# Attention stage: three late pairs of conditioning tiles get other places, and unit 3's weights go ahead of other loads

## The chip, the cores and the metric

The kernel runs on the 8 cores of one Trainium2 chip, and no core talks to another. Each core takes 8 of the 64 sequences and all of the weights. The time is the device time of the slowest core in microseconds (us): median 310.01 us of 3 runs (309.96 to 310.66) for the kernel before.

## The reference

Input are `x` (64 sequences, 32 tokens, 256 features) and `cond` (64 x 256). Four blocks follow each other, each added to its input: a conditioned transformer layer, a GRU over the 32 tokens, a pooled attention with norm, and 32 steps of a coupled oscillator (Runge-Kutta). The change is inside the first:

```
ada = cond @ ada_w + ada_b                    # 256 -> 6 * 256
shift1, scale1, gate1, shift2, scale2, gate2 = split(ada, 6)
x1 = ln(x) * (1 + scale1) + shift1
q, k, v = split(x1 @ qkv_w + qkv_b)           # 16 heads of 128
attn_out = softmax(q k^T * 128**-0.5) v
x = x + gate1 * (attn_out @ out_w + out_b)
x2 = ln(x) * (1 + scale2) + shift2
x = x + gate2 * (gelu(x2 @ ffn_w1 + ffn_b1) @ ffn_w2 + ffn_b2)
```

## The kernel before

Features lie on the partitions, the core's 256 tokens in the free dimension. The fp32 products of the attention are made of three matmuls each, from a high and a low part of both operands (`three`, L411). So each weight is first split: ScalarE copies the high part (`W_hi`, L846 and L852), and the low part `W_lo` is made by VectorE for the first 128 input rows (L1072, semaphore `wlo0`) and by GpSimd for the other 128 (L1557, semaphore `wlo1`).

The 16 heads are worked off in four units of four heads. For unit u TensorE projects q and k head by head (`project_qk`), makes the scores, and beside that attends with the probabilities of unit u - 1 and multiplies them with `out_w` (`attend`, `head_sum`). Each engine's list is written out by hand, in program order, and counts on semaphores to wait for the others.

Six pairs of small products make `ada` (`ada_tiles`, L424): for each of the six vectors eight matmuls of 128x128 weights on 8 columns. SCALE1 and SHIFT1 are made in the first norm, out of a first transfer of `ada_w` (512 KB, L372, semaphore `ld_ada`). GATE1, SCALE2 and SHIFT2 are made in units 1, 2 and 3 (`ADA_UNIT`, L229), GATE2 in the second norm; their columns come with a second transfer of 1,024 KB (L380, semaphore `ld_ada2`), for which TensorE waits in unit 1 (L555). VectorE adds the bias to each pair (`ada_add`, L1078). GATE1 is needed at L1213, SCALE2 and SHIFT2 in the second norm.

All loads are issued by SyncE in one queue: `x`, `cond`, the small vectors, the first part of `ada_w`, the weights of units 0, 1 and 2 with `out_w` of units 0 and 1 between them, the second part of `ada_w`, then four "late" tensors (`w_hh`, `wk`, `wo`, `coup`; L382, semaphore `ld_late`, full at 64), then `out_w` of unit 2, the weights of unit 3 (`load_unit(3)`, L384), `out_w` of unit 3, and the weights of the MLP and the GRU. `load_unit(u)` waits for u of 2 and more until the buffer is read (L356): for unit 3 `wlo0` at 5 and `wlo1` at 3, which are the last low parts of unit 1.

GpSimd's list in this stage: low parts of unit 1, splits of `out_w` for units 0 and 1 (L1501, L1508), then for unit 2

```
if u == 2:
    pool.wait_ge(ld_late, 64)
    TS(J_h[:, 0, :, :], cp[:, :, :], 1.0, None, M).then_inc(jsp, 1)
for third in range(3):
    ...
    TT(W_lo[:, s, 1, third, :], raw[:, s, 1, third, :], ...).then_inc(wlo1, 1)
```

(L1553 to L1557), then the second half of `J_h`, the splits of `ffn_w1` and of `out_w` for unit 2, and the low parts of unit 3. TensorE's `project_qk(u, 0)` begins with a wait for `wlo0` at 3u + 1 and `wlo1` at 3u - 1 (L431, L432): for unit 2 that is the second `W_lo` that GpSimd makes after this `J_h`.

Of the kernel before, what the change touches and what calls it, by code (L numbers as in the profile page):

```python
# [14 lines left out]
P = 128  # L15
# [124 lines left out]
def build(nc, xT, small, cond, ada_w, qkv_w, out_w, ffn_w1, ffn_w2, w_ih, w_hh, wk, wo, coup, out):  # L140
# [16 lines left out]
    with ctx:  # L157
# [67 lines left out]
        QB, KB, SB, OB, YB = (0, 1), (6, 7), 2, (3, 4), 5  # L225
        VB, STAT, IDLE_BANK = (QB[0], KB[0]), SB, KB[1]
        UP = (0, 1, 2)
        ADA_BANK = {SCALE1: OB[1], SHIFT1: OB[0], GATE1: SB, SCALE2: SB, SHIFT2: SB, GATE2: OB[0]}
        ADA_UNIT = {1: GATE1, 2: SCALE2, 3: SHIFT2}  # L229
        GI_BANK = {"r": 6, "z": 7, "n": 5}  # L230
        LATE_BANK = {"r": 3, "z": 4, "n": 7}

# [8 lines left out]
        def sem(name):  # L241
            return ctx.enter_context(nc.semaphore(name))

        ld_x, ld_small, ld_ada, ld_ada2, ld_ffn2, ld_ih, ld_late, stored = (sem(n) for n in (
            "ld_x", "ld_small", "ld_ada", "ld_ada2", "ld_ffn2", "ld_ih", "ld_late", "stored"))
        ld_ffn1 = [sem(f"ld_ffn1{kc}") for kc in range(KC)]
        ld_w = [[sem(f"ld_w{s}{kc}") for kc in range(KC)] for s in range(2)]
        ld_first = [sem(f"ld_first{third}") for third in range(3)]
# [100 lines left out]
        @block.sync  # L349
        def _(sp):  # L350
            def load_unit(u):
                s = u % 2
                for kc in range(KC):
                    if u >= 2:

                        sp.wait_ge(*((wlo1, 3 * (u - 2)) if kc else (wlo0, 3 * u - 4)) if u > 2 else (wsp1, 1) if kc else (wlo0, 2))  # L356
                        if u == 2:

                            sp.wait_ge(*((first_k, 1) if kc else (first_v, 1)))
                    sp.dma_start(flat(raw[:, s, kc, :, :]), qkv_w[u, :, kc, :]).then_inc(ld_w[s][kc], 16)  # L360

            def load_wo(u):
                s = u % 2
                if u >= 2:
                    sp.wait_ge(wosp, u - 1)
                sp.dma_start(flat(raw_wo[:, s, :, :]), out_w[u]).then_inc(ld_wo[s], 16)

            first = ADA_FIRST * P
            sp.dma_start(x_all[:, :, :], xT).then_inc(ld_x, 16)
            sp.dma_start(cnd[:, :, :], cond).then_inc(ld_small, 16)  # L370
            sp.dma_start(vec[:, :], small).then_inc(ld_small, 16)
            sp.dma_start(ada_sb[:, :, 0:first], ada_w[:, :, 0:first]).then_inc(ld_ada, 16)  # L372
            for third in range(3):
                own = slice(third * HU * DH, third * HU * DH + HU * DH)
                sp.dma_start(raw[:, 0, :, third, :], qkv_w[0, :, :, own]).then_inc(ld_first[third], 16)
            load_unit(1)
            load_wo(0)
            load_unit(2)
            load_wo(1)
            sp.dma_start(ada_sb[:, :, first:], ada_w[:, :, first:]).then_inc(ld_ada2, 16)  # L380
            for dst, src in ((hh, w_hh), (wk_sb, wk), (wo_sb, wo), (cp, coup)):
                sp.dma_start(dst[:, :, :], src).then_inc(ld_late, 16)  # L382
            load_wo(2)
            load_unit(3)  # L384
            load_wo(3)


            sp.dma_start(f1_raw1[:, :], ffn_w1[:, 1, :]).then_inc(ld_ffn1[1], 16)
            sp.wait_ge(wlo1, 3 * (NU - 2))
            sp.dma_start(f1_raw0[:, :], ffn_w1[:, 0, :]).then_inc(ld_ffn1[0], 16)  # L390
            sp.wait_ge(wlo0, 3 * NU - 4)
            sp.dma_start(f2_raw[:, :, :], ffn_w2).then_inc(ld_ffn2, 16)
            sp.wait_ge(fsp, KC)
            sp.dma_start(ih_raw[:, :, :], w_ih).then_inc(ld_ih, 16)
            for i, (lo, hi) in enumerate(((0, 8), (8, 16), (16, 24), (24, T - 1))):

                sp.wait_ge(rk_pool, 1 + at(hi, RK_POOL, "store"))
                sp.dma_start(out[:, lo:hi, :], flat2(xtb[:, lo:hi, :, :])).then_inc(stored, 16)
            sp.wait_ge(last_row, 1)
            sp.dma_start(out[:, T - 1:T, :], flat2(xtb[:, T - 1:T, :, :])).then_inc(stored, 16)  # L400
            sp.wait_ge(stored, 80)
# [3 lines left out]
        def _(pe):  # L405
# [71 lines left out]
            def scores(u, h):  # L477
                n = HU * u + h
                pe.wait_ge(q_ev, n + 1)
                pe.wait_ge(k_ev, n + 1)  # L480
                if h == 0 and u:
                    pe.wait_ge(ada_dn, u + 2)
                for i in range(NT):
                    for j in range(BT):
                        t = slice(i * P + j * T, i * P + j * T + T)
                        a = (i * HU + h) * T
                        r = pe.matmul(ps[j * T:j * T + T, SB, a:a + T], qk[:, h, 0, t], qk[:, h, 1, t], start=True, stop=True)
                if h == HU - 1:
                    r.then_inc(s_mm, 1)
# [54 lines left out]
            for u in range(NU):  # L544
                last_unit = u == NU - 1
                if u:
                    project_qk(u, 0)
                else:
                    project_first()
                if u >= 2:  # L550
                    head_sum(u - 2, 3)
                if u:
                    pe.wait_ge(soft, at(u - 1, SOFT, "sub"))
                    if u == 1:
                        pe.wait_ge(ld_ada2, 16)  # L555
                    ada_tiles(ADA_UNIT[u])
                project_qk(u, 1)
                scores(u, 0)
                project_qk(u, 2)
                scores(u, 1)  # L560
                if u and not last_unit:
                    attend(u - 1, 0)
                project_qk(u, 3)
                scores(u, 2)
                if last_unit:

                    attend(u - 1, 0)
                    scores(u, 3)
                    project_v(u, 0)
                    attend(u - 1, 1)  # L570
                    head_sum(u - 1, 0)
                    project_v(u, 1)
                    attend(u - 1, 2)
                    head_sum(u - 1, 1)
                    attend(u - 1, 3)
                    pe.wait_ge(k_ev, HEADS)
                    keep_busy(TAIL[0])
                    head_sum(u - 1, 2)
                    continue
                if u:  # L580
                    attend(u - 1, 1)
                    head_sum(u - 1, 0)
                project_v(u, 0)
                scores(u, 3)
                if u:
                    attend(u - 1, 2)
                    head_sum(u - 1, 1)
                project_v(u, 1)
                if u:
                    attend(u - 1, 3)  # L590
                    head_sum(u - 1, 2)
# [10 lines left out]
            keep_busy(IDLE[3])  # L602
            pe.wait_ge(gated, 4)
            stat([x_all[:, c, :] for c in range(KC)], ps[:, STAT, 0:TOK]).then_inc(ln_pe, 1)
            keep_busy(IDLE[4])
            pe.wait_ge(sqd, 2 * KC)
            stat([sq[:, c, :] for c in range(KC)], ps[:, STAT, TOK:2 * TOK]).then_inc(ln_pe, 1)
            pe.wait_ge(olo, HEADS)
# [211 lines left out]
        def _(act):  # L820
# [50 lines left out]
            def out_high(u, h):  # L871
                n = HU * u + h
                act.wait_ge(pv_mm, n + 1)
                if n >= 2:
                    act.wait_ge(y_mm, n - 1)
                act.activation(o_hi[:, n % 2, :], ps[:, OB[n % 2], 0:TOK], ACT.Identity,
                               bias=col("qkv_b", 2 * HEADS + n)).then_inc(ohi, 1)

            act.preload_act_table_set(LOG_EXP)
            act.wait_ge(consts, 1)  # L880
            norm(1)
# [159 lines left out]
        def _(dve):  # L1041
# [125 lines left out]
            for u in range(NU):  # L1167
                if u:
                    soft_sum(u - 1)
                key(u, 0)  # L1170
                if u:
                    soft_norm(u - 1)
                    ada_add(ADA_UNIT[u])
                key(u, 1)
                if u:
                    soft_turn(u - 1, range(BT))
                key(u, 2)
                if u == NU - 1:
                    key(u, 3)
                    out_low(u - 1, 0)  # L1180
                    soft_a(u)
                    soft_sum(u)
                    out_low(u - 1, 1)
                    soft_norm(u)
                    soft_turn(u, range(2))
                    value(u)
                    out_low(u - 1, 2)
                    soft_turn(u, range(2, BT))
                    out_low(u - 1, 3)
                    continue  # L1190
                weights_low(u + 1, 0)
                if u:
                    out_low(u - 1, 0)
                key(u, 3)
                weights_low(u + 1, 1)
                if u:
                    out_low(u - 1, 1)
                soft_a(u)
                if u:
                    out_low(u - 1, 2)  # L1200
                value(u)
                weights_low(u + 1, 2)
                if u:
                    out_low(u - 1, 3)
# [17 lines left out]
            for c in range(KC):  # L1222
                dve.wait_ge(cen, KC + c + 1)
                dve.wait_ge(sqd, KC + c + 1)
                modulate(c, ((SCALE2, M),))
            dve.wait_ge(rsd, 2)
            for c in range(KC):
                dve.wait_ge(modn, 3 + c + 1)
# [503 lines left out]
```

## Time and profile before

| what | value |
|---|---|
| median, 3 runs | 310.01 us |
| the profiled execution | 311.45 us |
| its span on the slowest core, core 2 | 309.5 us (page: 309.4) |
| spans of the 8 cores | 307.5 to 309.5 us |
| busy share, whole span | TensorE 78%, VectorE 72%, GpSimd 43%, ScalarE 38% |
| attention, MLP and GRU inputs | up to about 115 us, one third of the span |

The page and the timeline are of core 2. A row of the timeline gives start, duration, engine and line, operation, operands, and in brackets how long the engine was idle before it and who ended that. PEclk is the granted clock of TensorE, 1.00 for 2.4 GHz and 0.50 for 1.2 GHz. Durations of queued operations overlap a little; a distance between two starts is the better cost.

### The profile page before, as it was taken

How to read it: one execution, taken by the hardware profiler on the slowest of the kernel's cores; microseconds unless marked ns; L12 is line 12 of the kernel's file. 1: busy time of each engine (PE TensorE's matmuls, PEld its weight loads, DVE VectorE, ACT ScalarE, POOL GpSimd, SP SyncE). 2: the span in 40 equal slices, each digit the busy share in tenths (PEclk: the TensorE clock that was granted, in tenths of full speed). 3: DMA queues.
4: the chain of work that ended last, by engine and by line, in shares of the span. 5: the costliest groups of instructions: out<-in, count | busy, mean ns of one | idle time of the engine just before them, and what ended most of it. 6: DMA issues, size and time to landing. Idle time of an engine off the chain costs nothing.

```text
span 309.4 us, 11429 instructions; the slowest of 8 cores (307.5 to 309.5 us)
## 1 busy us (share of the span) xinstructions
PE 241.7 (78%) x4389; PEld 217.2 (70%) x4389; DVE 223.5 (72%) x1330; ACT 119.0 (38%) x546; POOL 132.0 (43%) x334
## 2 busy tenths in 40 slices
PE   7894799999999989988999856666666666566664
PEld 6883789898889979977888755555555555555553
DVE  3744176765655566655555369999999999999997
ACT  2653144534316565533434254333333333333331
POOL 3469478969602413223222016533333333333331
PEclk9798599999999995555555555555555555555555
DMA  5999993400000000000000000000000000000000
GB/s 119 294 313 310 325 293 106 157 3 2 0 2 0 2 0 6 2 4 3 2 4 3 1 2 3 3 2 12 3 3 3 11 3 2 4 8 5 3 3 8
DMA packets 5158, 15.72 MB, mean 51 GB/s; under 512 B 1008, under 2 KB 1392, under 8 KB 4976
## 3 DMA queue, kind: packets, MB, share of 16 engines
q1 hardware_dynamic: 5104, 15.00, 15.8%
q8 instruction: 34, 0.56, 0.8%
q14 instruction: 20, 0.16, 0.2%
HBM read 14.74 MB, written 0.26 MB: 48 GB/s over the span
## 4 chain that ended last, share of the span: by engine, by line
DVE 43%; PE 40%; DMA 7%; issue 4%; ACT 3%; POOL 1%; SPq 1%; DVEq 0%; ACTq 0%
PE ps L411 14%; PE ps L680 8%; DMA ada_sb<-ada_w 7%; DVE ps L1409 6%; DVE ps L1414 5%; DVE cubed L1423 4%; DVE th_h L1403 4%; DVE cubic L1419 4%; PE ps L697 2%; PE ps L690 2%; PE ps L503 2%; PE ps L424 2%; PE ps L650 2%; DVE s_p L1464 2%; DVE s_p L1452 2%
## 5 line engine op out<-in xcount | busy, mean ns | idle before, releaser
L800 PE MATMUL ps<-th_h,J_h 128*128 128x8 f16 x2048 | 77.7, 170 | 48.2 <-ACT th_h L1033 47.7
L800 PEld LDWEIGHTS ps<-th_h,J_h 128*128 128x128 f16 x2048 | 66.7, 105 | 59.4 <-ACT th_h L1033 58.4
L1033 ACT ACTIVATE th_h<-ps 128x16 f16<-128x16 f32 x127 | 23.4, 184 | 82.5 <-DVE ps L1409 82.4
L1423 DVE TENSOR_TENSOR_SCAN cubed<-cubic 128x64 f32<-128x64 f32 x128 | 36.3, 284 | 0.0
L680 PE MATMUL ps<-hp,hh_b 128*128 128x8 f16 x768 | 32.9, 170 | 0.4 <-DVE hp L1138 0.2
L1639 POOL TENSOR_TENSOR V__145<-Pp,Kt 128x64 f32<-128x64 f32 x32 | 10.2, 319 | 49.6 <-DVE Pp L1478 49.6
L680 PEld LDWEIGHTS ps<-hp,hh_b 128*128 128x128 f16 x768 | 27.7, 104 | 3.0 <-DVE hp L1138 0.3
L1409 DVE SCALAR_TENSOR_TENSOR ps<-ps,cubed 128x16 f32<-128x16 f32 x127 | 23.5, 185 | 1.3 <-PE ps L800 0.2
L1609 POOL TENSOR_TENSOR xtb<-xtb,terms__115 128x16 f32<-128x16 f32 x32 | 7.3, 229 | 39.8 <-DVE terms__115 L1324 39.8
L1414 DVE SCALAR_TENSOR_TENSOR ps<-ps,cubed 128x16 f32<-128x16 f32 x127 | 23.5, 185 | 0.0
L1403 DVE TENSOR_TENSOR th_h<-ps,th_h 128x16 f16<-128x16 f32 x127 | 21.8, 172 | 1.0 <-ACT ps L1035 1.0
L1035 ACT ACTIVATE ps<-ps 128x16 f32<-128x16 f32 x127 | 21.4, 168 | 0.0
L1419 DVE SCALAR_TENSOR_TENSOR cubic<-ps,cubed 128x48 f32<-128x48 f32 x96 | 20.1, 209 | 0.0
L1313 DVE TENSOR_TENSOR_SCAN ps<-chain,ps 128x48 f32<-128x48 f32 x32 | 8.4, 262 | 16.1 <-ACT chain L970 15.9
L411 PE MATMUL ps<-x_hi,W_hi 128*128 128x256 f32 x60 | 19.0, 317 | 0.1
L411 PE MATMUL ps<-x_hi,W_lo 128*128 128x256 f32 x60 | 17.7, 295 | 0.0
L411 PE MATMUL ps<-x_lo,W_hi 128*128 128x256 f32 x60 | 17.6, 293 | 0.0
L522 PE MATMUL ps<-idle 128*128 128x128 bf16 x205 | 15.4, 241 | 1.0 <-DVE idle L1045 1.0
L1089 DVE TENSOR_SCALAR qk<-ps,vec 128x256 f32<-128x256 f32 x16 | 7.8, 485 | 11.4 <-PE ps L411 10.6
L970 ACT ACTIVATE chain<-ps 128x16 f32<-128x16 f32 x32 | 6.2, 193 | 25.5 <-PE ps L680 25.5
L690 PE MATMUL ps<-hp,hh_b 128*128 128x8 f16 (+1 forms) x256 | 15.9, 180 | 0.0
L859 ACT ACTIVATE qk<-ps,vec 128x256 f32<-128x256 f32 x16 | 7.6, 473 | 21.1 <-PE ps L411 20.0
(233 smaller groups left out, 690.0 us busy)
## 6 DMA issues: line engine op xcount, KB each, us to landing
raw<-qkv_w SPq DMA_DIRECT2D x6, 768.0 KB, 12.1
raw_wo<-out_w SPq DMA_DIRECT2D x4, 512.0 KB, 11.3
raw<-qkv_w SPq DMA_DIRECT2D x3, 512.0 KB, 8.4
ada_sb<-ada_w SPq DMA_DIRECT2D x1, 1024.0 KB, 13.3
f_raw<-ffn_w SPq DMA_DIRECT2D x2, 512.0 KB, 10.2
f_raw<-ffn_w SPq DMA_DIRECT2D x1, 1024.0 KB, 5.7
hh<-w_hh SPq DMA_DIRECT2D x1, 768.0 KB, 12.9
ih_raw<-w_ih SPq DMA_DIRECT2D x1, 768.0 KB, 4.7
```

What stands on the lines that cost most here:

```text
L411: r = pe.matmul(out_, lhsT, rhs, start=first and i == 0, stop=last and i == n - 1, skip_group_check=skip)
L522: pe.matmul(ps[:, IDLE_BANK, 0:P], idle[:, :], idle[:, :], start=True, stop=True)
L680: r = pe.matmul(gate_sums[gate][:, c * B:c * B + B], hh_b[:, w_, k, ms], hp[:, part, k * B:k * B + B, 2], start=False, stop=part == 1 and ...
L690: r = pe.matmul(state_sums(t)[:, 0:n, c * B:c * B + B], hh_b[:, w_, k, ms], hp[:, 0:n, k * B:k * B + B, 2], start=False, stop=w_ == 0 and ...
L800: return pe.matmul(to[:, c * B:c * B + B], J_h[:, w_, kk, c * P:c * P + P], th_h[:, k % 2, part, kk * B:kk * B + B], start=first, stop=las ...
L1033: act.activation(th_h[:, k % 2, 0, :], before, ACT.Tanh).then_inc(rk_act, 1)
L1035: act.activation(th_ps, point, ACT.Tanh).then_inc(rk_act, 1)
L1403: inc(TT(th_h[:, k % 2, 1, :], th_ps if t or k > 1 else th[:, :], th_h[:, k % 2, 0, :], Su))
L1409: inc(STT(before, high_part, scale, wz, M, Ad))
L1414: inc(STT(point, couplings(k), scale, wz, M, Ad))
L1419: inc(STT(places(k + 1), couplings(k).unsqueeze(2).to_broadcast(shape), scale, wz.unsqueeze(2).to_broadcast(shape), M, Ad))
L1423: inc(dve.tensor_tensor_scan(flat(cubed[:, :, :]), factors(k), addends(k), 0.0, M, Ad))
```

## The change

- `ADA_UNIT` is now {2: GATE1, 3: SCALE2}; unit 1 makes no pair, and its `scores` waits for the softmax of unit 0 itself. SHIFT2 is made in the second norm, between the two `stat` products, into bank 1 beside columns not in use; 8 of the 18 idle matmuls there go. VectorE adds its bias after the multiplication with SCALE2.
- The first part of `ada_w` is issued by ScalarE at its very start, beside SyncE's queue.
- The second part is two transfers: 256 KB for GATE1 (`ld_ada2`), and 768 KB for the other three (`ld_ada3`, waited for in unit 3).
- `load_unit(3)` stands between these two. So the 768 KB and the four late tensors come behind unit 3's 1,536 KB.

```diff
-        ADA_BANK = {SCALE1: OB[1], SHIFT1: OB[0], GATE1: SB, SCALE2: SB, SHIFT2: SB, GATE2: OB[0]}
-        ADA_UNIT = {1: GATE1, 2: SCALE2, 3: SHIFT2}
+        ADA_BANK = {SCALE1: OB[1], SHIFT1: OB[0], GATE1: SB, SCALE2: SB, SHIFT2: QB[1], GATE2: OB[0]}
+        ADA_UNIT = {2: GATE1, 3: SCALE2}
...
-            sp.dma_start(ada_sb[:, :, 0:first], ada_w[:, :, 0:first]).then_inc(ld_ada, 16)
...
             load_wo(1)
-            sp.dma_start(ada_sb[:, :, first:], ada_w[:, :, first:]).then_inc(ld_ada2, 16)
+            for own in (slice(2 * P * GATE1, 2 * P * GATE1 + 2 * P), slice(2 * P * SHIFT2, 12 * P)):
+                sp.dma_start(ada_sb[:, :, own], ada_w[:, :, own]).then_inc(ld_ada2 if own.start == 2 * P * GATE1 else ld_ada3, 16)
+                if own.start == 2 * P * GATE1:
+                    load_unit(3)
             for dst, src in ((hh, w_hh), (wk_sb, wk), (wo_sb, wo), (cp, coup)):
                 sp.dma_start(dst[:, :, :], src).then_inc(ld_late, 16)
             load_wo(2)
-            load_unit(3)
             load_wo(3)
...
                 if h == 0 and u:
-                    pe.wait_ge(ada_dn, u + 2)
+                    pe.wait_ge(*((ada_dn, u + 1) if u in ADA_UNIT else (soft, at(u - 1, SOFT, "sub"))))
...
-                if u:
+                if u in ADA_UNIT:
                     pe.wait_ge(soft, at(u - 1, SOFT, "sub"))
-                    if u == 1:
-                        pe.wait_ge(ld_ada2, 16)
+                    pe.wait_ge(ld_ada2 if u == 2 else ld_ada3, 16)
                     ada_tiles(ADA_UNIT[u])
...
-            keep_busy(IDLE[4])
+            ada_tiles(SHIFT2)
+            keep_busy(IDLE[4] - 8)
             pe.wait_ge(sqd, 2 * KC)
...
+            first = ADA_FIRST * P
+            act.dma_start(ada_sb[:, :, 0:first], ada_w[:, :, 0:first]).then_inc(ld_ada, 16)
             act.preload_act_table_set(LOG_EXP)
...
                     soft_norm(u - 1)
-                    ada_add(ADA_UNIT[u])
+                    if u in ADA_UNIT:
+                        ada_add(ADA_UNIT[u])
...
                 modulate(c, ((SCALE2, M),))
+            ada_add(SHIFT2)
             dve.wait_ge(rsd, 2)
```

## Rows read from the trace of the kernel before

**Rows 1.** Chain of waits, core 2: start us, us, what
```profile
19.09 12.85 DMA ada_sb<-ada_w
...
33.92 2.76 PE ps L411 x12
```

**Rows 2.** Timeline of TensorE, core 2, units 1 to 3
```profile
32.08 1.84 PE L424 MATMUL ps<-cnd,ada_sb 128*128 128x8 f32 x8 [5.45 <-DMA ada_sb<-ada_w]
...
49.25 0.28 PE L411 MATMUL ps<-x_hi,W_hi 128*128 128x256 f32 x1
51.73 0.95 PE L424 MATMUL ps<-cnd,ada_sb 128*128 128x8 f32 x8
52.54 0.36 PE L411 MATMUL ps<-x_hi,W_hi 128*128 128x256 f32 x1
56.53 0.71 PE L503 MATMUL ps<-BD,V 128*128 128x128 f32 x4 [0.17 <-DVE BD L1127]
65.68 0.28 PE L411 MATMUL ps<-x_hi,W_hi 128*128 128x256 f32 x1
```

**Rows 3.** Stretches of core 2: ..., PEclk, DMA share, GB/s
```profile
0.00:27.30 27.30, 23.85 (x235) 19.98 (x235) 14.57 (x33) 14.26 (x28) 15.54 (x21) 1.00 0.88 251
0.00:36.36 36.36, 28.13 (x255) 24.30 (x255) 15.35 (x35) 15.53 (x31) 20.58 (x25) 0.91 0.90 269
36.36:46.24 9.88, 9.88 (x117) 8.58 (x117) 6.99 (x13) 4.18 (x10) 6.79 (x5) 0.82 0.99 313
29.00:31.00 2.00, 0.00 (x0) 0.00 (x0) 0.00 (x0) 0.00 (x0) 1.92 (x2) 0.66 1.01 343
39.00:41.00 2.00, 2.00 (x28) 1.74 (x27) 1.05 (x2) 1.33 (x4) 2.00 (x3) 0.78 0.98 322
```

**Rows 4.** Timeline of GpSimd, core 2
```profile
36.40 1.49 POOL L1554 TENSOR_SCALAR J_h<-cp 128x512 f16<-128x512 f32 x1 [3.97 <-DMA cp<-coup]
37.86 3.77 POOL L1557 TENSOR_TENSOR W_lo<-raw,W_hi 128x512 fp32r<-128x512 f32 x3
...
46.24 1.06 POOL L1501 TENSOR_SCALAR f_hi<-f_raw 128x1024 fp32r<-128x1024 f32 x1 [3.05 <-DMA f_raw<-ffn_w]
...
57.74 4.68 POOL L1557 TENSOR_TENSOR W_lo<-raw,W_hi 128x512 fp32r<-128x512 f32 x3
```

**Rows 5.** Timeline of SyncE's issue and of VectorE's last low part of unit 1
```profile
2.16 0.62 SPq L372 DMA_DIRECT2D ada_sb<-ada_w  x1
...
25.52 0.75 DVE L1072 TENSOR_TENSOR W_lo<-raw,W_hi 128x512 fp32r<-128x512 f32 x1
```

**Rows 6.** Core 1: timeline of TensorE, and the stretch in which its clock rises
```profile
32.04 1.85 PE L424 MATMUL ps<-cnd,ada_sb 128*128 128x8 f32 x8 [5.23 <-DMA ada_sb<-ada_w]
...
37.00:38.00 1.00, 1.00 (x9) 1.00 (x7) 0.94 (x3) 0.00 (x0) 1.00 (x1) 0.65 1.00 320
```

**Rows 7.** Core 6: its span and clock, and its GpSimd in the timeline
```profile
core 6: 309.4 us, clock 0.668
...
37.28 1.49 POOL L1554 TENSOR_SCALAR J_h<-cp 128x512 f16<-128x512 f32 x1 [4.61 <-DMA cp<-coup]
```

**Rows 8.** Second norm: timeline of TensorE and VectorE
```profile
92.73 1.17 PE L522 MATMUL ps<-idle 128*128 128x128 bf16 x18
93.94 0.76 DVE L1062 TENSOR_TENSOR xc<-xc,ada 128x256 f32<-128x256 f32 x2 [0.25 <-ACT sq L825]
94.19 1.13 PE L418 MATMUL ps<-sq,ones 128*128 128x256 f32 x4 [0.29 <-ACT sq L825]
96.31 0.76 DVE L1060 TENSOR_TENSOR xc<-xc,rs 128x256 f32<-128x256 f32 x2 [1.61 <-ACT rs L829]
```

**Rows 9.** First norm: timeline of TensorE and VectorE
```profile
3.83 2.04 PE L418 MATMUL ps<-x_all,ones 128*128 128x256 f32 x4
9.24 1.92 PE L424 MATMUL ps<-cnd,ada_sb 128*128 128x8 f32 x16 [0.91 <-DMA ada_sb<-ada_w]
10.39 0.36 DVE L1078 TENSOR_SCALAR ada<-ps,vec 128x8 f32<-128x8 f32 x2 [0.64 <-PE ps L424]
```

More of the change, by code:

```diff
@@ L242, in sem @@
             return ctx.enter_context(nc.semaphore(name))
-        ld_x, ld_small, ld_ada, ld_ada2, ld_ffn2, ld_ih, ld_late, stored = (sem(n) for n in (
-            "ld_x", "ld_small", "ld_ada", "ld_ada2", "ld_ffn2", "ld_ih", "ld_late", "stored"))
+        ld_x, ld_small, ld_ada, ld_ada2, ld_ada3, ld_ffn2, ld_ih, ld_late, stored = (sem(n) for n in (
+            "ld_x", "ld_small", "ld_ada", "ld_ada2", "ld_ada3", "ld_ffn2", "ld_ih", "ld_late", "stored"))
         ld_ffn1 = [sem(f"ld_ffn1{kc}") for kc in range(KC)]
```

## The prediction

> **What bounds the kernel now.** I read the chain of waits first. Up to about 115 us it runs through the transformer layer, and its longest piece there is a transfer: the second part of `ada_w`, issued at 19.09 us, lands 12.85 us later, and only then do eight small matmuls and the projections of unit 1 follow [rows 1]. TensorE's timeline shows the same from the other side: 5.45 us idle before those matmuls, from 26.63 to 32.08 us [rows 2]. The stretches show two more things. The DMA engines are full (share 0.98 to 1.01, 313 to 343 GB/s), so a transfer lands when the bytes ahead of it have moved. And TensorE's granted clock falls inside the idle time (0.66 of full in 29 to 31 us) and is back at 2.4 GHz only within 39 to 41 us [rows 3]. The last view is GpSimd's timeline: it waits 3.97 us for `coup`, the last late tensor, before it makes `J_h` and unit 2's low parts [rows 4]. Today nobody waits for those: TensorE needs the second of them at 49.25 us [rows 2], and it is ready at 40.37 (37.86 plus two thirds of 3.77).
>
> **Part 1: unit 1 without its pair.** The wait of 5.45 us and the eight matmuls (1.84 us at 1.2 GHz) go. What is late next? Unit 2 runs from its second projection at 52.54 to unit 3's first projection at 65.68 us in 13.14 us at full clock, and unit 1 has the same work between the same two places [rows 2]. It can start its second projection at 26.63, so TensorE comes to unit 2's first projection at 39.77 us instead of 49.25: 9.5 us early, if nothing else holds it. The `scores` of unit 1 now wait for the subtraction of the softmax, which VectorE has done before 26 us: nothing.
>
> **Part 2: what holds it.** Unit 2's first projection needs GpSimd's second low part, which comes after `J_h`, which needs all late tensors, and these now stand behind unit 3's weights. In the queue of before there are 9,015 KB up to and with `coup` (256 + 8 + 47 + 512, 3 x 512, 4 x 768, 2 x 512, 1,024, 768, 3 x 256). The new queue has unit 3's 1,536 KB ahead of it too: 10,551 KB. 1,536 KB are 1.57 MB, and at the 313 GB/s of the ten microseconds after 36.36 they take 5.0 us [rows 3]; I take 4.9, as single stretches reach 343. The engines must not run dry: ahead of `load_unit(3)` there are 6,711 KB = 6.87 MB, and 251 GB/s for 27.30 us are 6.85 MB [rows 3]. SyncE may issue unit 3 once VectorE's low part of unit 1 is done, at 26.27 us [rows 5], one microsecond ahead of that. So I count no gap, at worst one of 1 us.
>
> ScalarE's issue of the first part lets SyncE come to its weights 0.62 us earlier [rows 5]. I take 0.3 us off the whole stream for it, with 0 and 0.6 as ends. `J_h` then starts at 36.40 + 4.9 - 0.3 = 41.0 us. From there to the end of the second low part are 3.97 us [rows 4], so unit 2 can begin at 44.97 us, after TensorE has been idle for 44.97 - 39.77 = 5.2 us. **The stall of 5.45 us is not gone: it is one of 5.2 us, one unit later.**
>
> **Part 3: the clock after the stall.** After TensorE's return at 32.08 the low clock went on to 39.9 us (0.78 over 39 to 41 is 0.9 us of 0.50 and 1.1 us of 1.00 [rows 3]): 7.8 us. On core 1 the rise lies at 37.7 (0.65 over 37 to 38), 5.7 us after its return at 32.04 [rows 6]. With an idle time of the same length I expect the same fall, and 5.7 to 7.8 us at 1.2 GHz. What runs in them costs double: a head's projection takes 2.76 us [rows 1] against 1.44 (twelve matmuls, 0.12 apart).
>
> **The sum, taken at one place:** the first `attend` in unit 2, at 56.53 us now [rows 2]. New: 44.97, first projection 2.8, `head_sum` 1.4 (six matmuls), GATE1's pair 1.84: 51.0. From the second projection to this `attend` are 3.99 us (56.53 - 52.54 [rows 2]), plus 0 to 0.9 for what of it still runs at the low clock: 55.0 to 55.9. Core 2 gains 0.6 to 1.5 us. But the time is the slowest core's. Core 6, whose span of 309.4 us is next to core 2's 309.5, starts `J_h` 0.88 us later [rows 7] and would come to this place at 55.9 to 56.8. Against 56.53 the slowest core thus wins between 0.6 and -0.3 us; I take 0.3 us, the nearer to core 2's own rows.
>
> **What costs nothing.** Behind this place unit 2 is TensorE's own work as before. GpSimd is shifted by 4.6 us, but had waited 3.05 us for `ffn_w1` [rows 4], which keeps its place in the stream; its second low part of unit 3 moves from 60.9 (57.74 plus two thirds of 4.68 [rows 4]) to about 62.5, and TensorE wants it at 65.4. Cover 2.9 us; without it each microsecond counts in full. GATE1's 256 KB land before 30 us and are needed near 49, SCALE2's by 40 and needed near 67. In the second norm TensorE does 18 idle matmuls from 92.73 and then waits until 94.19 [rows 8]. The pair (0.81 us, 51.73 to 52.54 [rows 2]) and ten idle matmuls (10 x 0.063 = 0.63) end at 94.17: hidden by 0.02 us, and at most 0.3 us too late. VectorE's two additions (0.36 us, as at 10.39 [rows 9]) fall between 94.70 and 96.31, where it waits for the root [rows 8].
>
> **The first norm, and a rule against the change.** TensorE waits 0.91 us for the first part of `ada_w`, and VectorE 0.64 us for the products [rows 9]; an earlier transfer could save up to 0.64 us. It could also delay `x`, on which the mean at 3.83 us hangs [rows 9]: `x` would share the engines with 512 KB. Its own 256 KB took some 1.5 us, so another 256 KB beside them are 1.5 us as the worst end. Either way this chain ends in TensorE's arrival in unit 2, which has 5.2 us to wait there, so it stands in the sum at zero; the 1.5 us count only as far as they hold SyncE's waits up. The Trainium skill, "DMA: Bandwidth & Descriptors", section "Issuing engines are not separate DMA queues", says that transfers started by different engines run on the same 16 DMA engines and interleave, so that a second issuer saves only the time of issue. By that rule the saving is at most the 0.62 us of one issue, and `x` pays for it; no row here has two issuers at work.
>
> **The rivals.**
> 1. *A shorter stall and low clock: faster.* The stream gains its full 0.6 us and runs at 343 GB/s (1.57 MB in 4.6 us), so `J_h` starts 0.6 us earlier on every core, and the clock returns after 5.7 us everywhere, 0.9 us: 309.7 - 1.5 = 308.2 us. For it: no term of the sum stands at its best end. Against: the slowest of eight cores takes the unlucky end.
> 2. *The clock does not fall.* On core 2 it fell at 29.6, three microseconds after TensorE went idle (0.66 over 29 to 31 [rows 3]), so a stall that comes out under 3 us may keep it. Unit 2 then saves 3 us more, until GpSimd's low part of unit 3 binds at 62.5: 65.68 - 62.5 = 3.2 us gained, 306.8 us. Against: `J_h` would have to start 2 us earlier than the bytes allow.
> 3. *Slower: the low clock lasts longer than in before.* There the small matmuls came right at the return, and the dense projections after them ended the low clock. Now they come 4.2 us after it, in the middle. If the low clock then lasts 10 us, the second projection is slow throughout (1.4 us, of which the sum has up to 0.9) and part of the third too, of which the wait for VectorE's transposes hides some: 1.6 us over the sum, 311.3 us. A gap of 1 us in the stream at SyncE's wait would give 310.7 with the same sign. Slower it is from 1.2 us over the sum. For it: only the worst of eight cores counts, and no row has such a pair in mid-stretch. Against: three more microseconds of dense projections than before are at hand to end it.
>
> **How the numbers follow.** Forecast (the stall moves; its length and the low clock stay): 311.45 - 0.3 = 311.15 us for the profiled execution, whose span is 309.5. It was 1.44 us above the median of the runs, so the median becomes 310.01 - 0.3 = 309.7 us; its own range is 309.1 to 310.9. Chances: forecast 0.43, rival 1 0.22, rival 2 0.08, rival 3 0.27. A change within 0.3% (0.93 us) can't be told from none. Faster is rivals 1 and 2, 0.30; same 0.43; slower 0.27. The range takes in most of rivals 1 and 3 and leaves out rival 2: 307.9 to 311.5.
>
> **What would show it.** In the profile after: TensorE's wait for `ada_sb` in unit 1 gone; one of 4 to 6 us before L411 in unit 2, from near 40 us, ended by GpSimd's `W_lo` (L1557); `J_h` (L1554) near 41 us, after 8 us of waiting for `coup`; PEclk at 0.5 from about 42 to 52 us and 1.0 before 40; the first `attend` of unit 2 near 56. Wrong would be `J_h` before 39.5 or after 43 us, no low clock, a DMA share under 0.9 near 28 us, `x` landing after 4.5 us, or the mean of squares of the second norm starting later against the mean than now.

## The result: slower, 314.7 us against 310.3 us

The changed kernel took 314.68 us (median of 4 runs, 313.45 to 317.11). The kernel before, on the same chip beside it, took 310.34 us (4 runs, 309.96 to 311.12). The ratio is 1.015, with a 95% interval of 1.012 to 1.018. The forecast was 309.7 us with a range of 307.9 to 311.5: the sign and the size are both wrong. The profiled execution took 313.45 us; its slowest core is core 3. In some executions two or more cores show a granted clock of only 0.62 to 0.64 and the time is longer: four of the 23 runs of the kernel before in the last group below are left out of ratios and spans for it, while the changed kernel's longest run, 317.11 us with cores 4 and 5 at 0.64, is in.

The first view of the changed kernel is the list of its cores (span, granted clock):

```profile
core 0: 309.3 us, clock 0.681
core 1: 306.6 us, clock 0.674
core 2: 309.6 us, clock 0.681
core 3: 311.5 us, clock 0.673
```

Five microseconds lie between the best and the worst core of one execution. In the kernel before it is two (307.5 to 309.5 us).

TensorE on core 3 (timeline: start, duration, what, and in brackets the idle time before it). The wait of 5.45 us for `ada_sb` in unit 1 [rows 2] is gone. In its place:

```profile
37.93 0.60 PE L504 MATMUL ps<-BD,V 128*128 128x128 f32 x4
47.53 0.55 PE L412 MATMUL ps<-x_hi,W_hi 128*128 128x256 f32 x1 [8.28 <-issue]
51.51 1.71 PE L425 MATMUL ps<-cnd,ada_sb 128*128 128x8 f32 x8
58.38 0.71 PE L504 MATMUL ps<-BD,V 128*128 128x128 f32 x4
```

An idle time of some 8 us ahead of unit 2's first projection: the chain of waits has TensorE start at 47.53 us, 8.10 us after VectorE's work at 39.43 us. The first `attend` of unit 2 is at 58.38 us, and was at 56.53 us [rows 2]. What held it is in GpSimd's timeline on the same core, to be read beside [rows 4]:

```profile
43.49 1.49 POOL L1559 TENSOR_SCALAR J_h<-cp 128x512 f16<-128x512 f32 x1 [12.25 <-DMA cp<-coup]
44.95 3.71 POOL L1562 TENSOR_TENSOR W_lo<-raw,W_hi 128x512 fp32r<-128x512 f32 x3
...
61.42 4.23 POOL L1562 TENSOR_TENSOR W_lo<-raw,W_hi 128x512 fp32r<-128x512 f32 x3
```

`J_h` starts at 43.49 us instead of 36.40, and the second low part of unit 2 is ready at 47.4, where TensorE returns. Why `coup` lands so late is in the stretches of core 3 (the last three columns are PEclk, DMA share, GB/s), against [rows 3]:

```profile
26.00:28.00 2.00, 2.00 (x32) 1.83 (x30) 1.97 (x6) 1.75 (x5) 2.00 (x2) 1.00 0.42 93
28.00:30.00 2.00, 1.80 (x29) 1.55 (x28) 1.87 (x6) 1.62 (x4) 1.92 (x3) 1.00 0.92 250
0.00:26.32 26.32, 23.84 (x238) 20.36 (x239) 15.16 (x30) 14.07 (x28) 15.94 (x22) 1.00 0.88 259
28.00:43.49 15.49, 11.04 (x118) 9.59 (x117) 8.90 (x18) 5.21 (x11) 3.17 (x3) 0.99 0.99 288
0.00:43.49 43.49, 36.57 (x381) 31.46 (x381) 25.70 (x51) 20.70 (x41) 20.78 (x25) 1.00 0.90 263
53.00:55.00 2.00, 2.00 (x10) 2.00 (x11) 0.36 (x2) 0.27 (x1) 1.75 (x3) 0.50 0.90 276
```

The DMA engines nearly ran dry between 26 and 28 us: share 0.42, 93 GB/s. SyncE's timeline (start, duration of the issue) and its waits (us in total, times, longest) say why:

```profile
18.53 0.75 SPq L380 DMA_DIRECT2D ada_sb<-ada_w  x1
26.32 0.80 SPq L360 DMA_DIRECT2D raw<-qkv_w  x2
```

```profile
SPq L360 <- DVE W_lo L1075: 7.0, 1, 7.0
```

After GATE1's 256 KB SyncE waits 7.0 us for VectorE's low part and has nothing in flight behind it. A finer view of the same core cuts 18 to 45 us into 40 equal slices of 0.675 us:

```profile
GB/s 279 337 300 228 300 237 303 291 253 259 273 241 87 64 124 203 282 282 255 346 337 228 259 246 287 291 346 323 344 282 209 246 337 276 382 270 306 343 291 388
```

The rate falls at 26.1 us, before the issue at 26.32, and is back only at 28.8 us, 2.5 us after it. Against 270 GB/s, about the rate ahead of them, the four low slices lose (183 + 206 + 146 + 67) x 0.675 / 270 = 1.5 us.

Such a hole is there on cores 0, 3 and 5 (shares of 0.23, 0.42 and 0.71 in 26 to 28 us). On core 0 SyncE issued at 25.56 us, ahead of the fall of the rate at 26.0, and 12 GB/s still moved in 27 to 27.5 us; the rate was back at 28.0 to 28.5, again some 2.5 us after the issue. Cores 2, 4, 6 and 7 have none, but they too moved less from then on: 294 to 315 GB/s from 28 us to `J_h`, which starts at 42.2 to 43.5 us there. Only core 1, whose SyncE issued unit 3's weights first of all (at 24.91 us), kept its rate, and its `J_h` starts at 40.33 us:

```profile
26.00:28.00 2.00, 2.00 (x31) 1.83 (x31) 1.58 (x4) 1.62 (x4) 2.00 (x3) 1.00 0.87 285
0.00:40.33 40.33, 36.05 (x381) 31.27 (x381) 23.84 (x51) 20.66 (x41) 20.78 (x25) 1.00 0.92 284
```

284 GB/s for 40.33 us are 11.45 MB, and 263 GB/s for 43.49 us on core 3 are 11.44 MB: the same volume, 3.2 us later. Core 1 is the fastest core, by 1.4 us.

The low clock followed the idle time. It lasted 2.9 to 4.8 us after the return on seven cores and 9.3 us on core 3 (47.53 to 56.8 us; the stretch 53 to 55 above is still at 0.50, that is 1.2 GHz). Cores 0 and 3 resumed 0.2 us apart, their clocks returned after 2.9 and 9.3 us, and their spans differ by 2.2 us.

### The profile page after: what moved, and what is told of

The parts are those of the page before. It is cut to its first block, busy times and chain, and to the rows that moved or that the text cites. A ratio compares the mean times of both kernels' runs of the same rounds, so it can differ in the third digit from the quotient of the medians.

```text
span 311.5 us, 11415 instructions; the slowest of 8 cores (306.6 to 311.5 us)
## 1 busy us (share of the span) xinstructions
PE 241.8 (78%) x4381; PEld 216.5 (70%) x4381; DVE 225.7 (72%) x1330; ACT 119.0 (38%) x546; POOL 130.7 (42%) x334
## 4 chain that ended last, share of the span: by engine, by line
DVE 44%; PE 43%; issue 7%; ACT 4%; DMA 1%; DVEq 0%; ACTq 0%
PE ps L412 16%; PE ps L681 8%; DVE ps L1414 6%; DVE ps L1419 5%; DVE cubed L1428 4%; DVE th_h L1408 4%; DVE cubic L1424 4%; PE ps L698 2%; PE ps L691 2%; PE ps L504 2%; PE ps L419 2%; DVE s_p L1469 2%; DVE s_p L1457 2%; PE ps L673 1%; DVE Pp L1483 1%
## 5 line engine op out<-in xcount | busy, mean ns | idle before, releaser
L412 PEld LDWEIGHTS ps<-x_hi,W_hi 128*128 128x128 f32 x60 | 12.6, 209 | 9.0 <-issue 8.5
```

What stands on the lines that cost most here:

```text
L412: r = pe.matmul(out_, lhsT, rhs, start=first and i == 0, stop=last and i == n - 1, skip_group_check=skip)
```

## The experiments

Twelve kernels ran, in three groups of four. Each group had the kernel before beside it on the same chip: 310.43 us (20 runs), 311.25 us (17 runs) and 310.7 us (23 runs). Ratios are to that one, and between groups ratios compare better than times. The changed kernel itself ran in none of the three groups; its ratio is the 1.015 above. Diffs are against the changed kernel unless said otherwise.

### What ends the wait ahead of unit 2

**Unit 3's weights behind the late tensors and W_out of unit 2.**
```
-                if own.start == 2 * P * GATE1:
-                    load_unit(3)
 ...
             load_wo(2)
+            load_unit(3)
             load_wo(3)
```


> The changed kernel with one part undone: unit 3's weights are loaded behind the late tensors and out_w of unit 2 again, as in the kernel before. Theory (what the late tensors have ahead of them in the queue makes the new stall): J_h starts near 36 us instead of 43.3, TensorE's stall ahead of unit 2 falls from 8 us to under 1.5 us and its clock stays at 2.4 GHz there. Next GpSimd's second low part of unit 3, near 60.5 us, holds TensorE, which comes there at about 56. 305 to 308 us. Rival (ScalarE's issue of the first transfer, the smaller transfers of ada_w or the second norm cost the time): J_h as in the changed kernel, or J_h early and the time still 313 us or more.

Measured: 311.39 us, ratio 1.0019 (1.0000 to 1.0038). `J_h` came at 34.9 to 36.7 us, and the wait ahead of unit 2 shrank to 2.0 us or less with no low clock, near what was expected. The time did not follow: 305 to 308 us had been forecast. TensorE and GpSimd on core 1, the slowest (307.8 us):

```profile
60.08 0.55 PE L411 MATMUL ps<-x_hi,W_hi 128*128 128x256 f32 x1 [4.79 <-issue]
...
45.36 1.04 POOL L1505 TENSOR_SCALAR f_hi<-f_raw 128x1024 fp32r<-128x1024 f32 x1 [3.68 <-DMA f_raw<-ffn_w]
...
57.51 3.70 POOL L1561 TENSOR_TENSOR W_lo<-raw,W_hi 128x512 fp32r<-128x512 f32 x3
```

GpSimd splits `ffn_w1`, waiting 3.68 us for it, before it comes to unit 3's low parts, at 57.51 us. TensorE now arrives early and waits 4.79 us for them (3.0 to 5.1 us over the eight cores), and the low clock follows there, on this core until 68.7 us. The cover that the prediction named at this place is gone as soon as TensorE is early.

**GpSimd makes unit 2's low parts first, then waits for the late tensors.**
```
-                if u == 2:
-                    pool.wait_ge(ld_late, 64)
-                    TS(J_h[:, 0, :, :], cp[:, :, :], 1.0, None, M).then_inc(jsp, 1)
                 for third in range(3): ...      # unit 2's low parts
                 if u == 2:
+                    pool.wait_ge(ld_late, 64)
+                    TS(J_h[:, 0, :, :], cp[:, :, :], 1.0, None, M).then_inc(jsp, 1)
                     pool.wait_ge(jsp, 1)
```


> The changed kernel, loads untouched; only GpSimd makes the three low parts of unit 2 ahead of its wait for the late tensors and J_h. Theory (the stall comes through GpSimd's order alone): the wait for coup stays and ends near 43 us, but TensorE's stall ahead of unit 2 is gone. GpSimd's splits behind J_h (ffn_w1, out_w) then put its second low part of unit 3 near 60 us, and TensorE waits there some 4 us, with a low clock after it: 306 to 309 us. Rival (the weights of unit 2 or ScalarE's copies hold unit 2 too): a stall of over 3 us stays ahead of unit 2 and the time is 311 us or more.

Measured: 312.17 us, ratio 1.0054 (1.0035 to 1.0074). On core 7 (311.1 us):

```profile
63.05 0.55 PE L412 MATMUL ps<-x_hi,W_hi 128*128 128x256 f32 x1 [7.65 <-issue]
...
60.47 3.71 POOL L1558 TENSOR_TENSOR W_lo<-raw,W_hi 128x512 fp32r<-128x512 f32 x3
```

No wait ahead of unit 2, but 7.65 us ahead of unit 3, where some 4 us were expected, and so 312 us instead of 306 to 309. This and the run before it say the same: GpSimd's order holds TensorE twice, and freeing one place moves the stall to the other.

**No gap in the stream: `ada_w`'s last piece, 768 KB, ahead of unit 3's weights too, so that it is in flight while SyncE waits.**
```
-                if own.start == 2 * P * GATE1:
-                    load_unit(3)
+            load_unit(3)                         # behind the loop over the pieces
```


> The changed kernel with the 768 KB of ada_w ahead of unit 3's weights instead of behind them; the bytes ahead of coup stay the same. Theory (the gap of 26 to 28 us in the stream is worth 1.3 us, the slower stream after it the other 1.2 us of the miss): DMA share over 0.9 in 26 to 28 us, J_h near 42.0 us instead of 43.3, stall near 6.8 us, 313.0 us. Rival (the gap costs nothing, as the engines catch up): J_h at 43 us and 314.5 us as the changed kernel. Second rival (the low rate came with the gap too): J_h near 41 us and 312 us.

Measured: 311.48 us, ratio 1.0035 (1.0022 to 1.0049). Core 2:

```profile
28.00:41.31 13.31, 11.12 (x118) 9.67 (x118) 8.96 (x18) 5.64 (x12) 4.73 (x4) 1.00 1.01 331
...
41.31 1.49 POOL L1558 TENSOR_SCALAR J_h<-cp 128x512 f16<-128x512 f32 x1 [8.51 <-DMA cp<-coup]
```

`J_h` at 41.31 us, where the prediction had 41.0. So its count of bytes was right, and "no gap" was an error. The time fell by 3.2 us (314.7 to 311.5, with 310.3 and 310.4 for the kernels before), more than any of the three forecasts had. `J_h` came 1.5 us earlier in the mean of the eight cores (42.7 to 41.2 us), and the mean span of the cores fell by 1.8 us; the rest is in the distance of the slowest core from the mean, 3.0 to 1.3 us (table below), and why that shrank is not shown. What was lost has two parts: the hole itself on three cores, and on seven a lower rate behind SyncE's wait at a full share (core 2: 301 GB/s from 28 us to `J_h` in the changed kernel, 331 here). Which property of the order makes the lower rate stays open; that the order of the two transfers makes it, this run shows.

### What the low clock is worth, and what GpSimd holds behind it

**110 idle matmuls in the wait ahead of unit 2.**
```
                 if u:
+                    if u == 2:
+                        pe.wait_ge(k_ev, 2 * HU)
+                        keep_busy(110)
                     project_qk(u, 0)
```


> The changed kernel with 110 idle matmuls (about 6.9 us at 2.4 GHz) ahead of unit 2's first projection, where TensorE stands idle. Theory (the low clock after the stall costs 2 to 4 us on the slowest core): J_h and the stall's end stay (43.3 and 47.4 us), TensorE's clock stays at 2.4 GHz, 311 us, and the runs lie closer together than the 313.5 to 317.1 of the changed kernel. Rival (VectorE and ScalarE hide the slow matmuls): 314 us or more.

Measured: 314.95 us, ratio 1.0134 (1.0111 to 1.0156), no better than the changed kernel, though the clock stayed at 1.00 through unit 2 on six cores. Core 1, with 312.0 us the second slowest:

```profile
66.84 0.55 PE L412 MATMUL ps<-x_hi,W_hi 128*128 128x256 f32 x1 [2.96 <-issue]
...
63.81 4.16 POOL L1565 TENSOR_TENSOR W_lo<-raw,W_hi 128x512 fp32r<-128x512 f32 x3
```

What the clock gives back ends at GpSimd's low parts of unit 3, a wait of 2.96 us. And the low clock came back behind it: on core 1 from 66.2 to 69.7 us, on core 0, the slowest (313.3 us, a wait of 2.07 us), from 67.2 to 74.1 us. Three more kernels put the `ffn_w1` splits behind these low parts, the last two with one more edit each:
```
+                if u == NU - 1:
                     for k, src in ((1, f1_raw1), (0, f1_raw0)):
                         pool.wait_ge(ld_ffn1[k], 16)
```

**The splits behind, nothing else.**

> The changed kernel with GpSimd's two splits of ffn_w1 behind the low parts of unit 3; J_h stays ahead of unit 2's low parts. Theory (the wait behind J_h is the loss, the low clock follows it; with that low clock TensorE comes to unit 3 at about 65.5 us and GpSimd's low parts, at 61.5 us in the changed kernel, hold it for no more than 1 us): the stall of 6 to 8 us and the low clock stay, unit 3's low parts start near 54 us; 0.3 to 1.2 us faster than the changed kernel, 313.5 to 314.4 us. Rival (GpSimd at unit 3 is the larger part of the loss): 311.5 us or less.

Measured: 314.31 us, ratio 1.0118 (1.0094 to 1.0142). That is 0.4 us below the changed kernel by the times and 1.0 us by the ratios, whose intervals overlap. With the low clock in place GpSimd's second hold is thus worth little, as expected, and nothing that is clear of noise.

**The splits behind, with the 110 idle matmuls.**

> The run before this one with 110 idle matmuls in the stall ahead of unit 2. Theory: this takes away the low clock and, as unit 3's low parts are early, the wait that took its place when the idle matmuls stood alone; the clock stays high through units 2 and 3, TensorE reaches unit 3 near 64 us on cores that resume at 47 us and goes straight on; 3 to 4 us faster than the run before, 310 to 311.5 us. So a stall of 8 us at full clock, with nothing behind it, is worth what the kernel before loses by 5.45 us and its low clock. Rival (the low clock isn't worth 3 us, the shift of the work is): 313 us or more.

Measured: 313.25 us, ratio 1.0086 (1.0056 to 1.0116): the rival's figure (313 us or more), 1.5 us below the idle matmuls alone by the ratios, and only 1.1 us below the run before it, where I expected 3 to 4. TensorE's return ahead of unit 2 and VectorE's first subtraction of the second norm, on core 1 here, at full clock throughout:

```profile
48.41 0.36 PE L412 MATMUL ps<-x_hi,W_hi 128*128 128x256 f32 x1 [2.40 <-issue]
...
92.50 0.75 DVE L1059 TENSOR_TENSOR xc<-x_all,ps 128x256 f32<-128x256 f32 x2 [1.22 <-PE ps L419]
```

The same two places on core 0 of the run before it, where the low clock lasted to 56.76 us:

```profile
47.22 0.55 PE L412 MATMUL ps<-x_hi,W_hi 128*128 128x256 f32 x1 [8.09 <-issue]
...
95.32 0.75 DVE L1056 TENSOR_TENSOR xc<-x_all,ps 128x256 f32<-128x256 f32 x2 [1.22 <-PE ps L419]
```

From return to norm are 44.09 us at full clock and 48.10 us with 9.54 us of low clock: 4.0 us, 0.42 us for each one. Over the eight cores of that run, 2.8 to 4.9 us of low clock cost 1.3 to 1.7 us on six, and 8.7 and 9.5 us cost 3.9 and 4.0 us on two: 0.35 to 0.45 us for each. The idle matmuls saved that in the mean of the cores (310.0 to 308.2 us), but the slowest core then was one that returned late, at 48.4 us, or one whose clock fell all the same (core 7: 309.5 us, low clock from 47.6 us to 51).

**The splits behind, and no gap in the stream.**

> The changed kernel without both things that the sum missed: both 256 KB pieces of ada_w are sent ahead of unit 3's weights, so that the stream has no gap (J_h about 2.2 us earlier, as in the run that did this alone), and the ffn_w1 splits stand behind unit 3's low parts. Theory: what is left is the wait for J_h of 5 to 7 us with its low clock, which the sum priced like the wait removed: 309.5 to 310.7 us, no change from the kernel before. Rival (the slowest of the eight cores takes the long low clock in nearly every execution, and this alone keeps it slower): 311 to 312 us, with GpSimd early and one or two cores alone at the low clock beyond 54 us.

Measured: 312.12 us, ratio 1.0042 (1.0026 to 1.0057): the rival's figure. This kernel makes the prediction's own assumptions true (no gap, GpSimd free at unit 3), and it is still slower. Three of its cores kept the low clock until 53 to 54 us. The spans of all runs show what is left:

```
kernel                          mean of all cores   slowest core, mean   difference
before (20 runs)                      307.4               308.6             1.15
before (19 runs, third group)         307.6               308.7             1.0
changed (4 runs)                      310.1               313.1             3.0
changed, without its longest run (3)  309.7               312.3             2.65
no gap (10 runs)                      308.3               309.6             1.3
no gap, splits behind (12 runs)       308.3               310.0             1.7
splits behind (6 runs)                310.0               312.4             2.45
idle matmuls, splits behind (12)      308.2               311.4             3.2
```

Against the first group's kernel before, the changed kernel lost 2.7 us in the mean over the cores and 1.8 us in the distance of the slowest from it (2.2 and 1.5 us without its longest run). The wait now hangs on a transfer that lands at 41 us instead of one at 32. In the profiled executions TensorE's return differs by 2.0 us between cores in the kernel before (30.88 to 32.88 us), and by 2.8 us in this kernel (`J_h` 40.05 to 42.87 us). The length of the low clock comes on top: here it ended between 49 and 54 us. That these two make the whole difference is argued from the spans; no run takes the spread away by itself.

### The start, and both places freed

Five kernels. The first turns GpSimd's whole order round: unit 2's low parts, unit 3's, then `J_h` and the `ffn_w1` splits.
```
-                if u == 2:                        # ahead of unit 2's low parts
-                    pool.wait_ge(ld_late, 64)
-                    TS(J_h[:, 0, :, :], cp[:, :, :], 1.0, None, M).then_inc(jsp, 1)
                 for third in range(3): ...        # low parts of unit u
-                if u == 2:
+                if u == NU - 1:
+                    pool.wait_ge(ld_late, 64)
+                    TS(J_h[:, 0, :, :], cp[:, :, :], 1.0, None, M).then_inc(jsp, 1)
                     pool.wait_ge(jsp, 1)
                     ...                           # J_h's low part, ffn_w1's splits
```


> The changed kernel with GpSimd's orders alone turned round: the low parts of unit 2 are made first, then those of unit 3, and only behind them the two instructions for J_h and the splits of ffn_w1. The loads keep the changed kernel's order. Theory (GpSimd's order behind J_h is what the removed wait ran into, in two places: unit 2's low parts and unit 3's): no stall ahead of unit 2, TensorE goes on at 39.3 us at full clock; the idle-matmul run took 16 to 17 us from unit 2's return to unit 3 at full clock, so unit 3 is reached near 56 us instead of 66, with its low part ready; 303 to 306 us, both kernels beaten by 4 us or more. Rival 1 (the stall only moves on: what ends the next wait is unit 3's weights themselves, ScalarE's rounding or VectorE's low part): a stall of 3 to 7 us ahead of unit 3 with the low clock after it, as in the two runs that freed unit 2 alone, and 310 to 312 us. Rival 2 (the end of the span isn't set by these units any more): 308 to 309 us, with a wait for W_out, the ffn_w1 splits or ffn_w2 later.

Measured: **303.11 us**, ratio 0.973 (0.970 to 0.976). GpSimd and TensorE on core 0:

```profile
50.00 4.23 POOL L1558 TENSOR_TENSOR W_lo<-raw,W_hi 128x512 fp32r<-128x512 f32 x3
54.19 1.49 POOL L1561 TENSOR_SCALAR J_h<-cp 128x512 f16<-128x512 f32 x1
...
46.45 0.71 PE L504 MATMUL ps<-BD,V 128*128 128x128 f32 x4 [0.17 <-DVE BD L1130]
```

The first `attend` of unit 2 is at 46.45 us, ten earlier than before [rows 2]. No core has a wait above 0.9 us between 24 and 72 us, and the clock is 1.00 on all eight from 36 to 72. The spans lie within 299.3 and 299.9 us. There is still a hole in the stream (share 0.42, 150 GB/s in 26 to 28 us on this core), and it costs nothing: `J_h` is made at 54.19 us and waits for no transfer.

**The same, with `ada_w`'s first part issued by SyncE behind the small tensors, as before.**

> The run before this one with the transfer of ada_w's first part issued by SyncE again, behind the small tensors, as in the kernel before. Theory: the place of this issue is worth little: x lands about 0.4 us earlier and the add of SCALE1 is 0.4 us later, so 0.3 us either way of the run before. Rival (ScalarE's issue at the start delays x and with it everything, as unit 0 waits for x): 0.5 to 0.8 us faster than the run before.

Measured: 303.13 us, ratio 0.9726 (0.9701 to 0.9752): no difference.

**The kernel before, with GpSimd's new order and nothing else.**

> The kernel before with the same new order of GpSimd (low parts of units 2 and 3 ahead of J_h and the ffn_w1 splits), nothing else. Theory: in the kernel before GpSimd stands ready at unit 2, as TensorE waits there for ada_sb, so the 5.45 us stay and with them the low clock after them; unit 3 is held by nothing either; same time as the kernel before, 309.8 to 310.8 us. Rival (GpSimd's order is worth something by itself, whatever the ada transfers do): 307 to 309 us.

Measured: 311.77 us, ratio 1.0013 (0.9994 to 1.0032): no difference. The order alone brings nothing, as TensorE waits in unit 1 for `ada_sb`; the change alone costs 1.5%; both together bring 2.7%. The effects do not add up, since each removes one of two waits that lie behind each other.

**The changed kernel, with `ada_w`'s first part issued by SyncE.**

> The changed kernel with the transfer of ada_w's first part issued by SyncE again, behind the small tensors. Theory: same as the changed kernel within 0.5 us (314.2 to 315.2 us), with the gap in the loads and the stall of 6 to 8 us as they were. Rival (the start is where part of the loss is): 0.6 to 1.5 us faster, 313.2 to 314.1 us.

Measured: 314.85 us, ratio 1.0097 (1.0072 to 1.0123). The time is the changed kernel's, the ratio 0.5% below its 1.015. Some two thirds of the loss are thus not at the start. For the rest the two groups can't be told apart, but the pair above, which ran side by side, shows no difference.

**GpSimd's new order, and unit 3's weights sent late, as before.** The first diff of the experiments and the one above together.

> GpSimd's new order (low parts of units 2 and 3 ahead of J_h and the ffn_w1 splits) with unit 3's weights sent behind the late tensors and W_out of unit 2, as in the kernel before. This tells what the moved transfer of unit 3's weights is worth. Theory: GpSimd is free, so unit 3 is held by its weights' own landing alone: they were issued near 35 us and landed near 42 to 45 us when sent in this order, ScalarE's rounding and the low parts are then done by 50 us, ahead of TensorE at 55 us; 303 to 304 us, the same as with the weights ahead. Rival (the landing sets unit 3's low part late): a stall of 1 to 3 us at unit 3 and 305 to 308 us.

Measured: 302.40 us, ratio 0.9727 (0.9705 to 0.9749): as good, 0.6 us below the forecast's lower end. From the first experiment above, which has the same loads, it differs in GpSimd's order alone: 1.0019 there, 0.9727 here. Core 5, the slowest (300.4 us):

```profile
45.78 4.22 POOL L1557 TENSOR_TENSOR W_lo<-raw,W_hi 128x512 fp32r<-128x512 f32 x3
```

Unit 3's low parts are done at 50 us, with TensorE near 55. Moving these weights forward was not needed for the gain, and it made the gap.

## Why the prediction was wrong, step by step

- **Part 1, unit 1 without its pair: right.** TensorE was to come to unit 2's first projection at 39.77 us. The chain on core 3 has it free to go at 39.43 us.
- **Part 2, who holds it: right; how long: wrong.** GpSimd's low part behind `J_h` behind the late tensors was the holder. The first step that failed is "So I count no gap, at worst one of 1 us". It set the bytes ahead of `load_unit(3)` (6.87 MB) against 251 GB/s, a mean over the kernel before, and took the microsecond between 26.27 and 27.30 us as enough. Here the stream ran at 259 GB/s: at the issue at 26.32 us 6.82 MB had moved and 0.05 MB were left. And the issue did not refill the engines at once: the rate was back 2.5 us after it; a lower rate behind, on seven cores, came on top. The term was 4.9 us for 1.57 MB plus no gap; measured on core 3, `J_h` came 7.1 us later than core 2's before, and 7.7 us later than core 3's own (35.81 us). Without the gap, 41.31 us against the 41.0 forecast.
- **Part 3, the low clock: right that it falls, wrong about its length.** This is the second step that failed. The forecast was 5.7 to 7.8 us after the return. It was 2.9 to 4.8 us on seven cores and 9.3 on one, and the time is that one's. All eight cores of the kernel before lie within 5.7 to 7.8 us, so the range was right there and did not carry over to the new place. Five traced executions have this wait ahead of unit 2 and no idle matmuls: the changed kernel, the one without the gap, the one with SyncE's first issue, and two of the three with the splits behind. In these 40 cores the low clock lasted 2.8 to 4.9 us after the return on 31 and 8.5 to 9.6 us on nine, never between. On the nine, GATE1's pair, 4.0 us after the return, ran at the low clock from start to end (1.71 us); on the 31 the clock rose before or during it. In the kernel before, a pair comes right at the return. This is what rival 3 had named, but no run moves the pair, so that it makes the difference is not shown.
- **The sum: for core 2 the right number by luck, for the slowest core wrong.** Core 2's `attend` came at 55.84 us (forecast 55.0 to 55.9) by two errors that cancelled: its clock returned after 3 us, which made up for a `J_h` that was 2.5 us late. The slowest was taken as core 2 plus 0.9 us; core 3 was at 58.38 us, where 55.9 to 56.8 had been forecast.
- **"Behind this place unit 2 is TensorE's own work as before; cover 2.9 us": wrong in size, and hidden.** On core 2 GpSimd's second low part of unit 3 was ready at 64.2 us (61.63 plus two thirds of 3.79), not 62.5, with TensorE there at 65.0. The cover was 0.8 us and held only because TensorE came late: in the experiments in which it came earlier the cover was gone (waits of 2.96, 4.79 and 7.65 us above).
- **A cost that the sum had not.** Core 2 lost its lead of 0.6 us again in one instruction of VectorE. The last normalisation of `Pr`, after:

```profile
78.19 1.04 DVE L1120 TENSOR_TENSOR Pr<-Pr,sm 128x256 f32<-128x256 f32 x1
...
77.78 1.98 POOL L1513 TENSOR_TENSOR ih_lo<-ih_raw,ih_hi 128x512 f16<-128x512 f32 x2
```

  Before, it started at 78.79 us and took 0.44 us; both end at 79.23. GpSimd's two instructions of 0.99 us each had their boundary at 78.77 us, and VectorE's began there in effect. The Trainium skill, "SBUF — State Buffer", section "SBUF: two separate sides", says that an operation of VectorE with two SBUF inputs and one of GpSimd that reads SBUF exclude each other for the whole instruction. By that rule the one that comes first blocks the other. The trace agrees for the one case shown: `Pr` waited 0.6 us for the end of GpSimd's instruction. GpSimd's place did not move (77.77 us before, 77.78 after), so being 0.6 us earlier gave nothing.
- **Second norm, first norm: right.** On core 2 the mean of squares starts at 94.19 us and the multiplication by the root at 96.32, the same as before [rows 8]. The place of the first issue was worth nothing in the pair of runs side by side. The prediction had `x` pay for the second issuer; it landed 2.6 to 3.4 us after its issue, 2.6 to 3.0 before. It was the small vectors behind it that paid, landing after 4.3 to 7.1 us instead of 3.1 to 3.9; on core 2 TensorE waits 0.45 us for them now, and no longer for `ada_w`.
- **The rivals.** The first two did not come: `J_h` was early on core 1 alone, and the clock fell on every core. The third, slower, had chance 0.27 and named both mechanisms, a gap and a low clock of 10 us. Both occurred, together with more spread. It priced the gap at 1 us (with the lower rate behind it, it was 1.2 to 2.5 on seven cores) and treated the two as alternatives, which gave 310.7 and 311.3.

The largest error is not in a term. The analysis found that the stall moves to GpSimd's order, and stopped at its size. It did not ask what the change would bring if that order were another, nor that the next holder lay so close behind.

## What to carry to other kernels

When a wait is removed, follow each engine's own list of work to the next two places where the freed engine will ask for something, and put what is needed first ahead of what can wait; here two edits that are worth -1.5% and nothing alone are worth 2.7% together. Bytes over a mean rate say when a queue of transfers ends, but not that it stays full: here the rate came back only some 2.5 us after an issue, so a transfer that waits for a semaphore would have to be issued that much before the engines run dry. And on eight cores, price the slowest: a wait on a late transfer, with a clock that returns at an uncertain moment behind it, widens the spread as well as moving the mean.

## What the runs showed of the hardware

- A stream that ran nearly dry was back at its rate 2.5 us after the next issue (cores 0 and 3). Behind SyncE's wait even cores without a hole moved 294 to 315 GB/s at a DMA share of 0.98 to 0.99, where the same bytes in the other order went at 331 on core 2. A full share of the DMA engines is thus no full rate here, and this part is not explained.
- After idle times of about the same length (7.5 to 8.5 us) and the same work, TensorE's clock returned after 2.9 us on one core and after 9.3 on another; in 40 traced cores after 2.8 to 4.9 or after 8.5 to 9.6 us. Each microsecond at 1.2 GHz cost 0.35 to 0.45 us of this kernel's time.
- With 512 KB issued by ScalarE beside SyncE's queue, 47 KB that SyncE issued 0.9 us later landed after 4.3 to 7.1 us instead of 3.1 to 3.9.
- 6.3 us of idle matmuls kept the clock up across a further wait of 2.4 us on core 1, but not one of 2.05 us on core 7 of the same execution.
